# An adjacency matrix that is cast to f16 by the DMA on its way in, instead of by ScalarE after it landed

## What was changed

The eight adjacency transfers of a batch move from SyncE's queue to GpSimd's, and write f16 straight into `adjN`; the int32 staging area and ScalarE's eight casts are gone. The masks, and TensorE's first use of `adjN`, wait for the transfers themselves. For a later batch GpSimd issues the transfers after the roots of that batch's first layer norm, once the last product of layer 2 is done. Before, SyncE issued them when VectorE had made layer 2's last selection. SyncE's stacking of heads no longer waits for the casts.

```diff
-        adj_int = headpairs[:, :].bitcast(i32).rearrange("p (t n) -> p t n", t=NT)
...
-        def load_adjacency(sp, index):
+        def load_adjacency(pool, index):
             for t in range(NT):
-                sp.dma_start(adj_int[:, t, :], adj_dram[index, t * P:(t + 1) * P, :]).then_inc(S[f"adj_in{t}"], 16)
+                pool.dma_start(adjN[:, t, :], adj_dram[index, t * P:(t + 1) * P, :]).then_inc(S[f"adj_in{t}"], 16)
...
-        def cast_adjacency(act, b, t):
-            act.wait_ge(S[f"adj_in{t}"], at(f"adj_in{t}", b, 16))
-            nc.scalar.activation(adjN[:, t, :], adj_int[:, t, :], ACT.Copy).then_inc(S["adj_cast"], 1)
-
         def make_mask(dve, b, t):
-            dve.wait_ge(S["adj_cast"], at("adj_cast", b, t + 1))
+            dve.wait_ge(S[f"adj_in{t}"], at(f"adj_in{t}", b, 16))
...
         def stacks_front(sp, b):
-            sp.wait_ge(S["adj_cast"], at("adj_cast", b, NT))
...
                 load_nodes(sp, 0)
-                load_adjacency(sp, 0)
                 stacks_front(sp, 0)
...
                         sp.wait_ge(S["m_ready"], at("m_ready", b, H * OPS))
-                        load_adjacency(sp, b + 1)
                         stacks_front(sp, b + 1)
...
             def _(pool):
+                load_adjacency(pool, 0)
                 norm_roots(pool, 0, 0)
                 add_bias(pool, 0)
...
                     if b + 1 < B:
+                        pool.wait_ge(S["head_psum"], at("head_psum", b, 2))
+                        load_adjacency(pool, b + 1)
                         add_bias(pool, b + 1)
...
             def _(act):
-                for t in range(NT):
-                    cast_adjacency(act, 0, t)
                 for k in range(NT // 2):
                     normalise(act, 0, 0, k, x_next)
...
                         if b + 1 < B:
-                            cast_adjacency(act, b + 1, j - 3)
                             if j in (4, 5):
...
-                        for t in range(NT - 3, NT):
-                            cast_adjacency(act, b + 1, t)
...
-                    pe.wait_ge(S["adj_cast"], at("adj_cast", b, NT))
+                    for t in range(NT):
+                        pe.wait_ge(S[f"adj_in{t}"], at(f"adj_in{t}", b, 16))
```

More of the change, by code:

```diff
@@ L242, in build_program @@
                  "sums_spread", "sums_copied", "ctx_ready", "projected",
-                 "adj_cast", "masked", "biased", "adjT_psum", "adjT_ready",
+                 "masked", "biased", "adjT_psum", "adjT_ready",
                  "msg_psum", "msg_hi", "msg_parts", "ones_set", "agg_psum", "upd_psum",
@@ L266, in build_program @@
             "projected": NT, "x_done0": NT, "x_done1": NT, "x_done2": NT // 2, "x_done3": NT // 2,
-            "adj_cast": NT, "masked": NT, "biased": 1, "adjT_psum": NT, "adjT_ready": NT,
+            "masked": NT, "biased": 1, "adjT_psum": NT, "adjT_ready": NT,
             "msg_psum": NT // 2, "msg_hi": NT // 2, "msg_parts": NT // 2, "ones_set": 1, "agg_psum": NT, "upd_psum": NT,
```

## The program it belongs to

```python
# L0: masked attention, 8 heads of 32
scores = where(adj == 0, -inf, q @ k.T / sqrt(32)); x += softmax(scores) @ v @ Wo + bo
# L1: messages, mean over the column's neighbours
x += relu(h @ W_upd + (adj.T @ (h @ W_msg)) / max(deg, 1) + bias)
# L2: additive attention, 8 heads, edge embedding, then layer norm and elu
e = leaky(s1[:, None] + s2[None, :] + edge_emb[adj]); x += elu(norm(softmax(where(adj == 0, -1e9, e)) @ Wh))
# L3: additive attention, one head, softmax over the first node axis
x += elu(softmax(where(adj > 0, leaky(f1[:, None] + f2[None, :]), -9e15), axis=1) @ (h @ W))
```

## The kernel as it stood

| | |
|---|---|
| measured, median of 3 runs | 5694.38 us (5691.67 to 5699.61) |
| the profiled execution, its span | 5689.46 us, 5687.7 us |
| TensorE matmul busy | 4954.6 us, 87% |
| VectorE busy | 4784.2 us, 84% |
| ScalarE busy | 3766.0 us, 66% |
| GpSimd busy | 418.2 us, 7% |
| chain that ended last | PE 76%, DVE 17%, issue 4%, ACT 2% |
| adjacency transfers | 128 of 512 KB, median 8.0 us from issue to landing |

### Profiler output for the unedited kernel

How to read it: one execution, slowest core, us unless ns; L and a number is a source line. 1 busy time by engine, 2 the same in 40 slices (tenths; PEclk the granted TensorE clock), 3 DMA queues, 4 the chain that set the end, 5 groups by cost and what they waited for, 6 DMA issues and landing times.

```text
span 5687.7 us, 140537 instructions
## 1 busy us (share of the span) xinstructions
PE 4954.6 (87%) x58048; PEld 3854.4 (68%) x58048; DVE 4784.2 (84%) x9620; ACT 3766.0 (66%) x5937; POOL 418.2 (7%) x410
## 2 busy tenths in 40 slices
PE   6979799797997979979799797998979889798897
PEld 4767677675776767767677675776767767676676
DVE  6788887888878889788898888988889887897878
ACT  5667676676766767666676666766667666776665
POOL 0010100101001010010100101001010010100100
PEclk9989899898998989989899898998989999899998
DMA  2110111101111011110111201112011120111100
GB/s 89 39 53 17 68 38 39 53 17 68 38 39 54 15 68 39 39 60 10 68 38 39 64 6 68 39 39 67 2 68 39 39 67 2 68 39 56 50 16 24
DMA packets 124973, 247.54 MB, mean 44 GB/s; under 512 B 23088, under 2 KB 58544, under 8 KB 124336
## 3 DMA queue, kind: packets, MB, share of 16 engines
q1 hardware_dynamic: 122496, 237.59, 13.1%
q10 hardware_dynamic: 1840, 0.96, 0.1%
HBM read 154.05 MB, written 17.30 MB: 30 GB/s over the span
## 4 chain that ended last, share of the span: by engine, by line
PE 76%; DVE 17%; issue 4%; ACT 2%; POOL 0%; DMA 0%; SPq 0%; DVEq 0%
PE pair L751 17%; PE pair L770 9%; PE pair L699 9%; PE pair L984 8%; PE pair L740 7%; PE pair L896 4%; PE pair L916 4%; DVE wide L1200 3%; DVE wide L1208 2%; PE pair L367 2%; PE pair L788 2%; PE pair L381 2%; PE pair L390 2%; DVE stats L325 2%; PE pair L838 2%
## 5 line engine op out<-in xcount | busy, mean ns | idle before, releaser
L1031 DVE CUSTOM_DVE_ANT_0 zbuf<-pair,maskN 128x1024 f32<-128x1024 f32 x1024 | 1252.4, 1223 | 100.8 <-PE pair L740 85.2
L518 ACT ACTIVATE pbuf<-zbuf,nmax 128x1024 f32<-128x1024 f32 x1024 | 1169.1, 1142 | 96.3 <-DVE nmax L1031 96.3
L751 PE MATMUL pair<-identF,pbuf 128*128 128x128 f32 x8192 | 1110.5, 279 | 20.6 <-DVE wide L1040 20.6
L751 PEld LDWEIGHTS pair<-identF,pbuf 128*128 128x128 f32 x8192 | 886.9, 141 | 212.5 <-issue 183.7
L527 ACT ACTIVATE wide<-pair 128x512 f32<-128x512 f32 x1024 | 611.1, 597 | 449.6 <-PE pair L751 423.0
L612 ACT ACTIVATE zbuf<-headpairs,theta 128x1024 bf16<-128x1024 f32 x768 | 821.6, 1150 | 14.8 <-DVE wide L1208 13.5
L1040 DVE COPY wide<-pair 128x512 f32<-128x512 f32 x1024 | 706.7, 690 | 124.2 <-PE pair L751 103.2
L916 PE MATMUL pair<-adjN,wide 128*128 128x66 f16 x8192 | 562.7, 196 | 214.7 <-DVE wide L1208 183.7
L916 PEld LDWEIGHTS pair<-adjN,wide 128*128 128x128 f16 x8192 | 527.9, 99 | 248.6 <-issue 107.3
L770 PEld LDWEIGHTS pair<-wide,V 128*32 128x32 f32 x16384 | 390.2, 109 | 379.3 <-issue 291.1
L770 PE MATMUL pair<-wide,V 128*32 128x128 f32 x16384 | 643.1, 278 | 0.7
(11 more groups left out here) (155 smaller groups left out, 7804.7 us busy)
## 6 DMA issues: line engine op xcount, KB each, us to landing
headpairs<-in_adj SPq DMA_DIRECT2D x128, 512.0 KB, 8.0
headpairs<-adjT SPq DMA_DIRECT2D x1024, 64.0 KB, 2.0
headpairs<-s_rows SPq DMA_DIRECT2D x128, 512.0 KB, 7.3
qkparts<-in_x SPq DMA_DIRECT2D x16, 1024.0 KB, 5.3
out<-x SPq DMA_DIRECT2D x64, 256.0 KB, 2.7
w<-in_L_gnn_W SPq DMA_DIRECT2D x2, 256.0 KB, 8.7
s_rows<-qkparts SPq DMA_DIRECT2D x16, 32.0 KB
wq<-in_L_gnn_Wq SPq DMA_DIRECT2D x1, 256.0 KB, 4.5
```

Of the source, the lines that this page charges most:

```text
L518: nc.scalar.activation(pbuf[:, u % 3, :], zbuf[:, u % 3, :], ACT.Exp, bias=nmax[:, u:u + 1], scale=-1.0, accum_out=den[:, HG * g + r:HG * ...
L751: last = nc.tensor.transpose(bank[4 + half][:, q * P:(q + 1) * P], pbuf[:, u % 3, j * P:(j + 1) * P], identF[:, :])
L1031: nc.vector.tensor_tensor_reduce(out=zbuf[:, u % 3, :], in0=pair[u % 2][:, :], in1=maskN[:, it, :], scale=-1.0, scalar=3e38, op0=ALU.add, ...
```

## A guess before measuring

The prediction took TensorE to bound the kernel where the casts sit. It counted nothing for casts and wait and 3 us for the start: 5694.4 - 3 = 5691 us, no change that matters, range 5679 to 5714 us.

## Timing with the edit

Change in run time: -0.35%.

The changed kernel took 5676.13 us (median of 6 runs, 5673.81 to 5677.73), beside 5695.68 us before (6 runs, 5691.67 to 5699.61). The ratio is 0.9965, with a 95% interval of 0.9955 to 0.9975: faster by 0.25 to 0.45%, where no change was forecast. The profiled execution took 5676.57 us, with a span of 5674.8 us; before it was 5689.46 and 5687.7 us.

A forecast was written before the change was run, and what follows sets the result against it.

The forecast's parts named there:

- the eight casts and that wait: Batch boundaries: eight 1.06 us ScalarE casts a batch and VectorE's 1.66 us wait (25 us over 15 boundaries), counted as nothing.
- ScalarE's time: Later batches: eight casts of 1.06 us a batch on ScalarE, held not to set the end, counted as nothing.
- The start of the first batch: Before the first normalisation: without casts TensorE can start up to 5.6 us earlier, once; 3 us counted.
- The losses for which 2.6 us had been taken off: First batch: transfers issued before the roots, node load sharing DMA engines, masks before low parts; 3 of 5.6 us counted.
- The slower case: Each boundary: preparing eight transfers holds VectorE up before the last product, 1.5 us net at 15, about 5714 us; slower 0.26.
- The 4.58 us step: VectorE instruction beside GpSimd's 4.52 us of work, cited for the cost of GpSimd's transfer work during last-layer preparation.
- The data in time: Later boundaries: loads start at 712.9 us, first mask ran at 726.39; data ready at 1.29 us a tile, even twice that.

## Review

### Why the prediction was wrong

The main cause of the gain is a wait of VectorE that the prediction saw and priced at nothing. At each of the 15 boundaries between batches VectorE waited 1.66 us for ScalarE's first cast. With the masks made one turn of VectorE's loop later and all casts kept, the old kernel took 5682.27 instead of 5693.37 us, 11.1 us less; with 1.74 us of spare work put back on VectorE, the new kernel took 5686.55 instead of 5676.13 us, 10.4 us more.

- **The step that failed: "the eight casts and that wait leave engines that do not set the end; I count nothing for them".** For the wait this was wrong. It looked only at the stage where the wait stands. There TensorE's last product had 0.0 us of idle time, rightly, before and after. But behind that loop VectorE makes the low parts of queries and keys, and these start SyncE's stacking: 32 small transfers that lay out heads 0 to 3 for the next batch's score matmuls. The stacking is slower than its user (15.3 us for heads 1 to 3, where TensorE comes to head 3 in 13.85 us), so its head start decides whether they are there in time. It had 7.07 us before and has 8.84 us now. TensorE's unnamed waits ahead of the score matmuls (those that the profile puts down to "issue") fell from 13.4 to 0.2 us in all. Issuing the key stacks from a second queue, with VectorE's wait left as it was, gained 10.3 us too: this shows the place where the loss was paid. The clue was on the page of the kernel before, 13.4 us of idle time put down to "issue" in the score group.
- **ScalarE's time: right.** The eight casts of 1.06 us a batch were worth nothing as work. Eight copies of the same size put back in their places took 5675.24 us, against 5676.13 us without.
- **The start of the first batch: right in kind, too small.** 3 us were counted, and 5.6 us taken for the most. TensorE started 6.6 us earlier, as ScalarE begins to normalise with the first tiles' shifts, at 32.33 us, and the last shift came at 33.03. At the first scores 4.45 us of that was left in the profiled execution, where the first query product took 5.87 us instead of 3.75. In the traces of the two other kernels with the same first batch (VectorE delayed at later boundaries; spare copies on ScalarE there) that product took 4.39 and 3.70 us, and the first scores came 6.4 and 7.0 us earlier than before. So the 4.45 us is the low end, and why the product was slow in this execution is open. The losses for which 2.6 us had been taken off were not where they were expected: the first root ran at 28.90 us instead of 29.00, and the node tiles' statistics began at 27.57 instead of 27.68.
- **The slower case, GpSimd's issue of transfers holding VectorE up: it did not happen.** Eight issues took 4.30 us, and VectorE's small steps beside them stayed at 0.15 us; no step longer than 0.69 us stood there. The 4.58 us step that the fear rested on stood beside GpSimd's addition of the bias, not beside transfers. The Trainium skill, "SBUF — State Buffer", section "Who interferes with whom", has VectorE's two-port modes and GpSimd lock each other out for a whole instruction; the first batch's mask of 3.77 us beside GpSimd's addition of 4.59 us agrees, where masks alone take 0.42 us. That 4.58 us step stands right ahead of the last masks and the low parts, in both kernels, and takes 0.35 us where no addition runs beside it. So it too takes head start from the stacks, 4.2 us by these figures; moving the addition was not tried.
- **The data in time: right.** In the whole trace of the changed kernel the masks waited 1.7 us for a transfer, both times in the first batch.

The sum: the boundaries measured 10.4 and 11.1 us. What 10.4 us leaves of 5693.37 - 5676.13 = 17.2 us is 6.8 us, put down to the start: no run took the start away by itself, but the 6.4 and 7.0 us of the two traces, of which 5.7 and 5.4 us are left at the second batch's first scores, come near it. The 28 runs of the kernel before that gave 5693.37 us are the better base than the six beside the result (19.6 us).

### What to carry to other kernels

An engine that never waits in one stage does not make a wait beside it free: follow what the delayed engine does next, up to the next stage's first users. A chain of many small transfers on one queue is a stage of its own; compare its issue time for all users (here 15.3 us for three heads) with the time in which they are reached (13.85 us), for where it is the slower of the two, its head start decides: here 1.66 us less of it, at 15 boundaries, cost 10 to 11 us. Idle time put down to "issue" ahead of a matmul that reads what transfers wrote is worth a second look, even at 13 us in 5,688.

### What the runs showed of the hardware

The transfer that casts took no less of the transfer engines' time than the one that does not, though it writes half the bytes. The queues in the page after (packets, MB, share of 16 engines):

```profile
q1 hardware_dynamic: 104064, 170.47, 10.0%
q0 software_dynamic: 18432, 33.56, 3.4%
```

SyncE's queue fell from 13.1% to 10.0% with 237.59 - 170.47 = 67.12 MB less, 3.1 points, and GpSimd's queue took 3.4% for 33.56 MB, the same tiles as f16. They landed in a median of 7.2 us, against 8.0.

Part of the gain was paid back by slower matmuls. TensorE's busy time rose from 4954.6 to 4972.6 us for the same 58,048 matmuls, mostly in layer 2's selections:

```profile
L907 PE MATMUL pair<-adjN,wide 128*128 128x66 f16 x8192 | 574.7, 198 | 214.6 <-DVE wide L1199 185.4
...
L907 PE MATMUL pair<-maskN,wide 128*128 128x66 f16 x8192 | 572.9, 198 | 0.0
```

Before they took 562.7 and 560.9 us. The two groups overlap; together they were busy for 571.8 us before and 583.6 us after. It was so in each kernel without the unnamed waits (576.4 us for the first group with the masks later), and with VectorE's delay put back it was 563.8 us. Over batches 2 to 16 the stretch from the first scores to layer 0's first output product fell from 1490.3 to 1472.1 us, and the stretch from layer 2's first weighted sums to the start of the last product rose from 1607.4 to 1616.1.

The trace shows on what clock the slower ones ran. In every batch TensorE waits 5.90 us for VectorE ahead of the last 128 selections, and in that wait its granted clock falls from 1.0 to 0.5, from 2.4 to 1.2 GHz. In the second batch it fell at 672.2 us before, 3.4 us ahead of the last selections, and 62 of that batch's 1,024 selections started on the lower clock; after, it fell at 669.8 us, 1.6 us ahead of them, and 96 did. Over all batches it fell 2.0 to 4.1 us ahead of them before and 1.3 to 1.8 us after. In the whole run the selections on the lower clock were 1,028 of 16,384 before and 1,559 after, 1,554 to 1,630 in the three other kernels without the waits, and 1,100 with VectorE's delay put back. The mean granted clock of the span was 0.947 after and 0.949 before. Why the clock falls at another point of that wait was not tried.
